# A mixture-of-experts unit chain: multiply the routing rows into the up product in PSUM, then silu's output with that

## The edit

The two multiplications of a unit are merged into one function. The first now multiplies the up product by the routing rows, in place in PSUM, and waits for the matmuls and the routing rows but not for silu. The second multiplies silu's output by that product and waits for silu and for the first. Gate and up of unit n + 2 now wait for the second one of unit n (`h_ready`), where they waited for the first (`prod_ready`). At the start, where the first multiplications of units 0 to 2 stood apart from their second ones, each pair now stands together.

```diff
-        def unit_dve_prod(dve, n, s):
+        def unit_dve_h(dve, n, s, use):
+
+            u = ps_gu[:, s % 2, 1, :]
+            dve.wait_ge(gu_done, n + 1)
+            dve.wait_ge(comb_loaded[s % 3], 32 * use)
+            nc.vector.tensor_tensor(u, u, comb_of[:, s % 3, :], ALU.mult).then_inc(prod_ready, 1)
             dve.wait_ge(silu_ready, n + 1)
-            nc.vector.tensor_tensor(hidden[:, s % 3, :], hidden[:, s % 3, :], ps_gu[:, s % 2, 1, :],
-                                    ALU.mult).then_inc(prod_ready, 1)
-
-        def unit_dve_h(dve, n, s, use):
             dve.wait_ge(prod_ready, n + 1 + CREDIT)
-            dve.wait_ge(comb_loaded[s % 3], 32 * use)
-            nc.vector.tensor_tensor(hidden[:, s % 3, :], hidden[:, s % 3, :], comb_of[:, s % 3, :],
-                                    ALU.mult).then_inc(h_ready, 1)
+            nc.vector.tensor_tensor(hidden[:, s % 3, :], hidden[:, s % 3, :], u, ALU.mult).then_inc(h_ready, 1)
...
             route_dve(dve, cg, group, 0)
-            unit_dve_prod(dve, 0, 0)
             head_dve_sums(dve, ch, one, 2)
-            unit_dve_prod(dve, 1, 1)
+            unit_dve_h(dve, 0, 0, 1)
             head_dve_inverse(dve, ch, one, 2)
-            unit_dve_prod(dve, 2, 2)
+            unit_dve_h(dve, 1, 1, 1)
             head_dve_out(dve, ch, one, BG, 2)
-            unit_dve_h(dve, 0, 0, 1)
-            unit_dve_h(dve, 1, 1, 1)
+            unit_dve_h(dve, 2, 2, 1)
             norm_dve_stats(dve, one, 2)
...
                         if not (s == 0 and is_(t, 0)):
-                            unit_dve_prod(dve, n + 2, s + 2)
-                        unit_dve_h(dve, n + 2, s + 2, 2 * t + (s + 2) // 3 + 1)
+                            unit_dve_h(dve, n + 2, s + 2, 2 * t + (s + 2) // 3 + 1)
...
         def gate_up(pe, n, s, j, g):
 
-            pe.wait_ge(prod_ready, n - 1 + CREDIT)
+            pe.wait_ge(h_ready, n - 1 + CREDIT)
```

## What the kernel has to compute

```python
x = x + tanh(g_xattn) * wkv(time_decay, time_first, layernorm(x), ctx)    # x: 16 x 128 x 256
y = layernorm(x).reshape(-1, 256)                                        # 2048 tokens
probs = softmax(y @ gate_weight.T)                                       # 32 experts
combine = (top 8 of probs, normalised, those under TAU dropped, normalised again)   # tokens x 32
def expert_step(acc, (w_gu, w_d, c_e)):
    g, u = split(y @ w_gu.T, 2)                                          # 96 each
    h = silu(g) * u
    return acc + h @ w_d.T * c_e[:, None]
x = x + tanh(g_ffn) * scan(expert_step, zeros, all 32 experts)
```

## The kernel as it stood

| what | value |
|---|---|
| measured, median of 3 | 522.03 us |
| profiled execution, span | 520.4 us |
| PE busy | 417.0 us (80%) |
| VectorE (DVE) busy | 401.6 us (77%) |
| ScalarE (ACT) busy | 234.6 us (45%) |
| GpSimd (POOL) busy | 233.2 us (45%) |
| chain that ended last | DVE 50%, PE 24%, issue 14%, ACT 7%, DMA 3% |
| 260 to 404 us: PE, DVE busy | 129.59 us, 126.72 us of 144 |
| 404 to 520 us: PE, DVE busy | 111.04 us, 46.44 us of 116 |

### Profiler output for the unedited kernel

How to read it: one execution, slowest core, us unless ns; L and a number is a source line. 1 busy time by engine, 2 the same in 40 slices (tenths; PEclk the granted TensorE clock), 3 DMA queues, 4 the chain that set the end, 5 groups by cost and what they waited for, 6 DMA issues and landing times.

```text
span 520.4 us, 7376 instructions
## 1 busy us (share of the span) xinstructions
PE 417.0 (80%) x1936; PEld 184.1 (35%) x1936; DVE 401.6 (77%) x833; ACT 234.6 (45%) x413; POOL 233.2 (45%) x229
## 2 busy tenths in 40 slices
PE   1003596686896888979798989989898999999995
PEld 1002232232342333434343433434343444444442
DVE  6998988978889888898989899888888653333333
ACT  4732538446475453527253543635362533333331
POOL 2666456664666544435244443353443432232231
PEclk9999887998898899999999999999999999999999
DMA  8913253161520202211120203121212133121111
GB/s 290 348 31 91 60 158 113 30 177 47 154 92 34 69 21 82 81 63 61 47 78 26 87 20 127 26 85 39 77 47 64 59 88 116 62 71 71 60 61 40
DMA packets 25183, 43.67 MB, mean 84 GB/s; under 512 B 4256, under 2 KB 6688, under 8 KB 25152
## 3 DMA queue, kind: packets, MB, share of 16 engines
q1 hardware_dynamic: 24864, 43.27, 26.0%
q10 hardware_dynamic: 288, 0.04, 0.0%
HBM read 40.93 MB, written 2.36 MB: 83 GB/s over the span
## 4 chain that ended last, share of the span: by engine, by line
DVE 50%; PE 24%; issue 14%; ACT 7%; DMA 3%; POOL 1%; DVEq 1%; SPq 0%; POOLq 0%; ACTq 0%
PE ps_gu L966 15%; PE ps_acc L975 7%; DVE hidden L797 6%; DVE hidden L803 5%; DVE work L717 4%; ACT L414 2%; DVE work L711 2%; DVE work L712 2%; DVE work L679 2%; DVE work L697 2%; DMA comb_of<-comb_dram 2%; ACT hidden L425 1%; DVE work L723 1%; DVE work L705 1%; DVE eq_s L776 1%
## 5 line engine op out<-in xcount | busy, mean ns | idle before, releaser
L574 POOL TENSOR_TENSOR h_lo<-hidden,h_hi 128x512 f16<-128x512 f32 x96 | 114.5, 1193 | 159.5 <-ACT h_hi L431 159.5
L966 PE MATMUL ps_gu<-xn_hi,w_hi 128*128 128x512 f16 x384 | 149.3, 389 | 4.2 <-DVE hidden L797 3.8
L966 PE MATMUL ps_gu<-xn_lo,w_hi 128*128 128x512 f16 x384 | 148.7, 387 | 0.0
L966 PE MATMUL ps_gu<-xn_hi,w_lo 128*128 128x512 f16 x384 | 148.4, 386 | 0.0
L431 ACT CAST h_hi<-hidden 128x512 f16<-128x512 f32 x96 | 59.1, 616 | 197.2 <-DVE hidden L803 197.2
L797 DVE TENSOR_TENSOR hidden<-hidden,ps_gu 128x512 f32<-128x512 f32 x96 | 65.5, 683 | 74.5 <-ACT hidden L425 74.4
L975 PE MATMUL ps_acc<-h_hi,w_hi 128*128 128x512 f16 x192 | 74.5, 388 | 17.0 <-POOL h_lo L574 16.5
L803 DVE TENSOR_TENSOR hidden<-hidden,comb_of 128x512 f32<-128x512 f32 x96 | 69.1, 720 | 9.0 <-DMA comb_of<-comb_dram 4.0
L975 PE MATMUL ps_acc<-h_hi,w_lo 128*128 128x512 f16 x192 | 74.3, 387 | 0.0
L975 PE MATMUL ps_acc<-h_lo,w_hi 128*128 128x512 f16 x192 | 74.3, 387 | 0.0
L425 ACT ACTIVATE hidden<-ps_gu 128x512 f32<-128x512 f32 x96 | 56.8, 592 | 34.2 <-PE ps_gu L966 34.1
(11 more groups left out here) (191 smaller groups left out, 513.6 us busy)
## 6 DMA issues: line engine op xcount, KB each, us to landing
comb_of<-comb_dram SPq DMA_DIRECT2D x64, 192.0 KB, 2.8
w_stage<-in_weights SPq DMA_DIRECT2D x24, 384.0 KB, 4.0
comb_of<-comb_dram SPq DMA_DIRECT2D x64, 128.0 KB, 3.0
comb_of<-comb_dram SPq DMA_DIRECT2D x64, 64.0 KB, 2.5
ctxT<-in_ctx SPq DMA_DIRECT2D x4, 512.0 KB, 10.2
xT<-in_xt SPq DMA_DIRECT2D x4, 512.0 KB, 9.8
out_y<-xT SPq DMA_DIRECT2D x8, 256.0 KB, 3.1
x_nat<-in_x SPq DMA_DIRECT2D x1, 1536.0 KB, 10.9
```

Source lines behind the costliest of these rows:

```text
L574: nc.gpsimd.tensor_tensor(h_lo[:, s % 3, :], hidden[:, s % 3, :], h_hi[:, s % 3, :], ALU.subtract).then_inc(hl_ready, 1)
L966: last = nc.tensor.matmul(ps_gu[:, s % 2, gu, :], w[:, col], xx[:, kh, tok], start=(kh == 0 and i == 0), stop=(kh == KH - 1 and i == 2))
```

## A guess before measuring

VectorE, 88% busy, was taken to bound the steady steps, TensorE the last fifth. Gains of 10.4 us less 6.2 us lost gave 4.2 us, shaded to 3: 519.0 us, with 8 in 10 between 513 and 526.5 us.

## On the chip

Run time went up by 1.4%.

The changed kernel took 529.2 us (529.17 to 529.78, 4 runs) beside 521.94 us for the kernel before: ratio 1.0142, interval 1.0127 to 1.0156, 7.3 us slower. Its profiled execution has a span of 527.1 us, 6.7 us more than the 520.4 us before.

The account below looks back on a forecast made before the run.

Parts of the forecast that it names:

- The step on the start: Start: gate and up of units 2 to 4, and transposes VectorE needs, wait for unit 0's routing rows; 5.5 us lost.
- a later wait for rows: After the start: the routing rows come late once again, costing 0.7 us more.
- the sum for the steady steps: Steady steps and last unit: hidden silu wait 7.4 us, quicker multiplications 2.4 us, shorter last chain about 0.65 us; 10.4 us gained.
- the hidden silu wait: Steady steps: a 0.68 us product fills VectorE's 0.73 us silu wait; about 0.7 us a step over 10.5 steps, 7.4 us.
- faster multiplications: Some 66 units before the tail: both multiplications read PSUM at 683 ns, instead of one taking 720 ns; 2.4 us gained.
- 0.65 us at the end: Last unit, where TensorE sets the pace: its chain is shorter by about 0.65 us.
- the second silu wait: Steady steps: 0.41 us gained, then handed back, as the exponential follows silu on ScalarE and does not move.
- The step that judged it cheap in steady steps: Steady steps: PSUM bank released 0.7 us later, absorbed by about 3 us of TensorE idle time a step.
- The other side: Steady gain mostly lost to TensorE's later start, startup loss whole or enlarged by low clock: about 526 us; slower by over 0.2%: 0.26.

## Looking back

### Why the prediction was wrong

**What it said.** 519.0 us, a gain of 3 us, made of 10.4 us gained in the steady steps and the last unit, less 6.2 us lost, nearly all of it at the start, with the rest held back as caution. Measured were 529.2 us against 521.9 us, outside the range of 513 to 526.5 us.

**The main cause of the measured time is the start.** With the new form, places and release for units 0 to 2 alone the old kernel took 530.17 us, 8.2 us slower than its neighbour; with the old start put back under the new form the kernel took 521.52 us, no measurable difference from the kernel before. In the kernel before, the first multiplication of these units did not need the routing rows, and it alone freed the PSUM bank; so gate and up of units 2, 3 and 4, from 65.46 us on, ran while the rows were written to DRAM and read back. In the changed kernel the first of them starts at 73.10 us, after 7.30 us of idle TensorE. The transposes that VectorE's next norm needs follow these matmuls, so VectorE, after having waited 3.68 us for the rows, waits 4.33 us more.

**The step on the start had most of the mechanism and too small a size.** It said that gate and up of units 2 to 4, and the transposes behind them, would wait for the routing rows, and put 5.5 us on it, 6.2 us with a later wait for rows. The last operation of the first sequence's routing came 7.66 us late, and the new start alone cost 8.2 us. Two things were off. It named no cost of the new places, but with the pairs moved and form and release left old the kernel took 526.65 us, 4.7 us more: VectorE itself stands still for the rows, ahead of work that needs none; the other 3.5 us came with the new form and its release. And it took 72.37 us, when unit 0's second multiplication ran in the kernel before, as the time at which the rows let it run; that operation had no wait before it, and in the changed kernel the rows let the first multiplication run at 71.46 us.

A slower clock was part of it: in the windows from 70 to 78 us the granted clock was 0.50 in the changed kernel, the 1.2 GHz level, where TensorE had been idle for 7.30 us before 73.10 us, and from 70 to 82 us it was 1.00 in the kernel before, whose gate and up had run since 65.46 us. In the changed kernel 14 of the 36 matmuls of gate and up started 0.43 us apart, in the kernel before 9, and at full clock they start 0.216 us apart; five more at the slow rate are about 1.1 us. VectorE's first operation behind the transposes is 8.77 us late, 84.24 against 75.47 us, and 1.1 us of that is made up before the routing ends. The Trainium skill, "TensorE: Matmul & The Clock Gate", section "Wait — 56ns, not 53.3ns?", gives 426.7 and 215.7 ns between starts of matmuls of 512 columns at the two levels, and the trace agrees.

**The step that failed is the sum for the steady steps.** It took the hidden silu wait of 0.7 us a step as a gain of the whole kernel, 7.4 us, with 2.4 us for faster multiplications and 0.65 us at the end, 10.4 us in all. With the old start put back, all of this together was worth 0.45 us (521.52 against 521.97 us), with an interval that holds zero. In the changed kernel each of six steady steps was only 0.09 to 0.21 us shorter, 0.15 us on average. The local effects were there. One step, in us from the start of the routing's last operation, which writes `c_s` (278.17 us before, 284.58 us after); units are counted from the one after that which follows this operation at once:

| event | before | after | lead |
|---|---|---|---|
| second unit, second multiplication | 11.77 | 11.78 | -0.01 |
| third unit, second multiplication | 14.37 | 13.73 | 0.64 |
| fourth unit, second multiplication | 18.41 | 18.10 | 0.31 |
| operation of the running sums, L697 | 19.34 | 19.03 | 0.31 |
| fifth unit, second multiplication | 21.94 | 21.22 | 0.72 |
| maximum over the exponential | 22.87 | 22.69 | 0.18 |
| last operation of the next routing | 28.08 | 27.92 | 0.16 |

Timeline of VectorE in the changed kernel, 285 to 324 us:

```profile
298.31 0.69 DVE L803 TENSOR_TENSOR hidden<-hidden,ps_gu 128x512 f32<-128x512 f32 x1 [0.21 <-ACT hidden L425]
298.92 0.69 DVE L679 TENSOR_TENSOR_SCAN work<-work 128x258 f32<-128x258 f32 x1
299.64 1.03 DVE L683 SCALAR_TENSOR_TENSOR e<-work,decay 128x128 f32<-128x128 f32 x2
300.59 1.37 DVE L688 TENSOR_TENSOR e<-work 128x256 f32<-128x256 f32 x1
301.89 0.69 DVE L800 TENSOR_TENSOR ps_gu<-ps_gu,comb_of 128x512 f32<-128x512 f32 x1
302.68 0.69 DVE L803 TENSOR_TENSOR hidden<-hidden,ps_gu 128x512 f32<-128x512 f32 x1
...
303.61 0.60 DVE L697 SCALAR_TENSOR_TENSOR work<-work,par 128x128 f32<-128x128 f32 x2
...
305.80 0.69 DVE L803 TENSOR_TENSOR hidden<-hidden,ps_gu 128x512 f32<-128x512 f32 x1
307.27 0.19 DVE L763 MAX8 e_s<-E_s 128x8 f32<-128x32 f32 x1 [0.79 <-ACT E_s L414]
```

The same stretch of a step of the kernel before, timeline of VectorE, 286 to 316 us:

```profile
293.87 1.74 DVE L683 SCALAR_TENSOR_TENSOR e<-work,decay 128x128 f32<-128x128 f32 x2
295.54 0.41 DVE L688 TENSOR_TENSOR e<-work 128x256 f32<-128x256 f32 x1
295.87 0.67 DVE L797 TENSOR_TENSOR hidden<-hidden,ps_gu 128x512 f32<-128x512 f32 x1
296.58 0.69 DVE L803 TENSOR_TENSOR hidden<-hidden,comb_of 128x512 f32<-128x512 f32 x1
...
297.51 0.60 DVE L697 SCALAR_TENSOR_TENSOR work<-work,par 128x128 f32<-128x128 f32 x2
```

- The hidden silu wait gives 0.65 us in this step. In other steps it gives up to 0.73 us, but there the three pairs before it, whose multiplications start further apart than before the change, had lost up to 0.24 us.
- The lead of 0.64 us shrinks to 0.31 us at the fourth unit. The two operations L683 and L688 take 2.40 us instead of 2.15 us: while GpSimd splits the hidden rows (300.48 to 301.68 us) L688 takes 1.37 us instead of 0.41 us; before, the slow one was L683. And the two multiplications start 0.79 us apart instead of 0.71 us. In the six steps 0.02 to 0.33 us a step are lost here.
- The further 0.41 us at the fifth unit, the second silu wait, are lost to the exponential, as the prediction said: ScalarE runs it after silu and a table load, and silu stands behind work that VectorE releases by its operation at L697, one of the running sums. From L697 to the maximum it is 3.53 or 3.54 us in each of six steps of the kernel before; whatever VectorE saves between the two is lost. In the six steps this is 2.2 of the 3.6 us by which VectorE's wait for the exponential grew; over all twelve it grew from 2.5 to 8.3 us.
- In the changed kernel the same stretch takes 3.53 to 3.95 us, 1.1 us more in six steps together, 0.13 us of it in this one. The prediction had no such term. In five of the six steps the silu ahead of the exponential starts 0.41 to 0.42 us after gate and up's last matmul does, which is as this matmul ends: TensorE holds it. In the kernel before it starts 0.58 to 1.05 us after that matmul. With the banks released early the stretch is 3.52 to 3.54 us again. The timelines of TensorE and ScalarE, changed kernel, 285 to 324 us:

```profile
304.57 0.38 PE L962 MATMUL ps_gu<-xn_hi,w_lo 128*128 128x512 f16 x1
```

```profile
304.99 0.60 ACT L425 ACTIVATE hidden<-ps_gu 128x512 f32<-128x512 f32 x1
305.61 1.28 ACT L414 ACT_TABLE_LOAD   x1
306.90 0.23 ACT L414 ACTIVATE E_s<-lg_s 128x32 f32<-128x32 f32 x1
```

- The faster multiplications gained nothing. Their busy time fell from 134.6 to 132.6 us, but the second one started later behind the first, and in the same six steps the 36 pairs took 50.0 us from start to start without the waits, where they took 48.8 us before.
- The later release is a small part as far as it was priced: alone in the old kernel it cost 0.9 us (0.7 to 2.4 us by the interval). The step that judged it cheap in steady steps was about right there, except that in the last routing step TensorE sets the pace and the 0.8 us are paid in full. Under the new form the held silu of the point above adds to it.
- At the end TensorE's wait before the last down fell from 1.43 to 0.88 us, 0.55 us gained where the step had 0.65 us. But TensorE waits 0.43 us once more, at 436.44 us, until VectorE has read out a group's sums, and from the end of the last routing to the end of the kernel it is 103.83 us, against 103.70 us before.

Summed over the six steps, VectorE's waits for silu and for gate and up fell from 7.7 to 1.5 us, 6.2 us gained; its wait for the exponential grew from 1.0 to 4.6 us, and its operations took 2.2 us more from start to start (157.7 to 159.9 us). With 0.5 us less of other waits, 0.9 us are left. These shares are read from the traces; no run took the exponential's wait, GpSimd's work or the spacing of the multiplications away by itself, so their causes are not shown.

**The other side was named.** The strongest adverse case put in words, steady gain handed back and startup loss whole or larger through a low clock, is what happened, but it was priced at 526 us. It put the whole handing back on TensorE's later start; in the traces that is one part beside the exponential and VectorE's own slower operations.

### What to carry to other kernels

When two factors are reordered to hide one wait, ask what else each operand's arrival gates: here the operand moved to the front came by way of DRAM, and the operation that used to free a PSUM bank without it now waited for it, which cost 8.2 us in three units of 96. A wait inside a cyclic chain is worth its length only if every later wait of the step moves with it; follow the lead event by event through one whole step, and count only what is left at its end; here 0.64 us became 0.16 us. A startup whose first units were taken out of the loop and interleaved by hand should be kept apart from a change meant for the steady loop.

### What was unexpected in the hardware

- A VectorE multiplication with one input in PSUM keeps its duration beside GpSimd: 684 to 700 ns and 686 to 690 ns over 96 instances each in the changed kernel. With both inputs in SBUF the same operation took 684 to 1578 ns in the kernel before. The Trainium skill, "SBUF — State Buffer", section "Who interferes with whom", says that a VectorE instruction with two SBUF inputs contends with a GpSimd instruction that reads SBUF, and that one with at most one SBUF input does not, outside its 2-port modes; for these multiplications the trace agrees. Which other operation is slow moved as well: the mean of L688, with both inputs in SBUF, went from 613 to 733 ns, that of L683 from 665 to 726 ns, and that of L679 from 939 to 690 ns.
- Writing the product back into PSUM costs next to nothing: 693 ns in place, 683 ns from PSUM to SBUF. The start of the dependent second multiplication came a median of 0.79 us after the first, 0.72 us before. With the product in SBUF it was 0.78 us, so PSUM is not the reason; what is stays open.
- A table load on ScalarE took 1.28 us and the exponential started 0.01 us after it, and the load itself 0.02 us after the silu before it. The Trainium skill, "ScalarE: Activation LUTs", section "What ACT_TABLE_LOAD costs", has 1283 ns for the load, which agrees, and a drain of about 1380 ns besides, which this trace does not show; here the switch costs 1.3 us.
